# Attention in masked half blocks of 64 tokens, with the down projection's weights prepared in the first feed-forward tile

### What is the reference?

```python
def attn(x, Wq, bq, Wdown, bdown, Wup, bup, Wout, bout):   # x: [4, 8192, 1024]
    q = x @ Wq + bq
    k, v = split((x @ Wdown + bdown) @ Wup + bup)          # latent 256, 16 heads of 64
    q = apply_rope(q); k = apply_rope(k)                   # rotation by position
    att = softmax(einsum('bthd,btgd->bthg', q, k) / 8)     # 16 x 16 over the heads of ONE token
    return einsum('bthg,btgd->bthd', att, v).reshape(B, T, D) @ Wout + bout

def ffn(x, w_gate, w_up, w_down):                          # int32 weights, scale 1/127
    return (silu(x @ wg.T) * (x @ wu.T)) @ wd.T            # hidden 3072

x = x + layernorm(attn(layernorm(x)))
x = x + layernorm(ffn(layernorm(x)))
```

### Which lines change?

Tokens of a 128-token block are split by parity into two halves. A step of attention is done for 64 tokens at a time (a "pair" of slots, 64 pairs): 16 score products of 64 x 64 (4 tokens x 16 heads on both sides, a mask of 4 added rows), two of them stacked on the 128 partitions. A row of scores is 64 wide where it was 128. One maximum, one sum, one reciprocal, one multiply and one copy serve a pair; the value products are 32 matmuls of 32 columns for a pair, where it was 16 of 64 columns. The stages of a pair lie further apart in slots, and the lists of jobs, of layer norms and of loads are placed anew. Loads of x and stores of y are split in two by token parity. GpSimd prepares the 48 gate and up blocks in the attention pass, one per 2.8 slots (before, 72 blocks, one per 1.9 slots), and the 24 down blocks after it, in buffers of the feed-forward stage (which lie over the later output buffer), while the first tile's gate and up steps run; their stores are issued by the queue that issues the weight pieces.

```diff
...
 SLOTS = 16
+NPAIR = PER_CORE // 64
 NSLOT = SLOTS * TILES
 LEAD = 4
 XT_SLOT = {0: 13, 1: 14, 2: 14, 3: 15}
-LN1_STAT = {0: 6, 1: 8, 2: 10, 3: 12}
-PROJ = {0: ["L0", "Q0"], 1: ["L1"], 3: ["V0", "V1", "Q1"], 4: ["V2", "V3", "Q2"],
-        5: ["V4", "V5"], 6: ["V6", "V7"], 7: ["K0", "K1", "Q3"],
-        8: ["K2", "K3", "Q4"], 9: ["K4", "K5"], 10: ["K6", "K7"],
-        11: ["Q5", "Q6"], 12: ["Q7"]}
+LN1_STAT = {0: 1, 1: 10, 2: 12, 3: 13}
+LN1_LOAD_AT = {0: -2, 1: 0, 2: 7, 3: 11}
+PROJ = {0: ["L0"], 1: ["L1", "Q0"], 2: ["V0", "V1", "Q1"], 3: ["K0", "K1"],
+        4: ["K2", "K3"], 5: ["V2", "V3", "Q2"], 6: ["V4", "V5", "Q3"],
+        7: ["K4", "K5"], 8: ["K6", "K7"], 9: ["V6", "V7", "Q4"], 10: ["Q5"],
+        11: ["Q6"], 12: ["Q7"]}
 NV = 6
...
+        dp_st = ExitStack()
+        pinb = sbuf(dp_st, "pinb", [128, 4, 4, 256], BF16)
+        poutb = sbuf(dp_st, "poutb", [128, 2, 5, 256], BF16)
+        dp_st.close()
...
-        def prep_slot(i):
-            return -14 + (i * 19) // 10
-
         PREP_STEP, PREP_STORE = {}, {}
-        for i in range(NPREP):
-            PREP_STEP.setdefault(prep_slot(i), []).append(i)
-            PREP_STORE.setdefault(prep_slot(i) + 1, []).append(i)
+        for i in range(NPREP_A):
+            at = -14 + (i * 28) // 10
+            PREP_STEP.setdefault(at, []).append(i)
+            PREP_STORE.setdefault(at + 1, []).append(i)
...
+                    vb = {3: 0, 6: 1, 7: 2, 10: 3}.get(s)
                     if vb is not None:
                         B = 4 * T + vb
-                        sp.wait_ge(S["vst%d" % (B % 2)], 16 * (B // 2 + 1))
+                        sp.wait_ge(S["v_job"], V_COUNT[JOB_AT[("V", T, 2 * vb + 1)]])
+                        for G in range(2):
+                            sp.dma_start(
+                                vt_s[B, G].rearrange("g t j d -> (t j) g d"),
+                                v_tm[64 * G:64 * G + 64, B % 2, :].rearrange(
+                                    "p (g d) -> p g d", d=64)
+                                ).then_inc(S["vst%d" % (B % 2)], 16)
+                    vb = {5: 0, 8: 1, 11: 2, 14: 3}.get(s)
+                    if vb is not None:
+                        B = 4 * T + vb
+                        sp.wait_ge(S["vst%d" % (B % 2)], 32 * (B // 2 + 1))
                         if B >= NV:
-                            sp.wait_ge(S["p_av"], 4 * (B - NV) + 4)
+                            sp.wait_ge(S["p_av"], 2 * (B - NV) + 2)
                         sp.dma_start(v_sb[:, B % NV, :, :],
-                                     vt_s[B].rearrange("g (t j) d -> (g t) j d", t=8)
+                                     vt_s[B].rearrange("q g t j d -> (q g t) j d")
...
+                    if t == 0 and k == 24:
+                        sp.wait_ge(S["pout0"], prep_stored(NPREP - 2))
+                        sp.wait_ge(S["pout1"], prep_stored(NPREP - 1))
                     if not (t == 0 and k < 2):
                         piece(PIECES * t + k)
+                    if t == 0 and 5 <= k < 21:
+                        for i in range(3 * (k - 5) // 2, 3 * (k - 4) // 2):
+                            down_store(NPREP_A + i)
...
+            for i in range(NPREP_A, NPREP_A + 3):
+                gp.dma_start(pinb[:, i % 4, :, :], ffw_r[i]).then_inc(S["pin%d" % (i % 4)], 16)
+
+            def down_prep(i):
+                q, o = pinb[:, i % 4, :, :], poutb[:, i % 2, :, :]
+                gp.wait_ge(S["pin%d" % (i % 4)], 16 * (i // 4 + 1))
+                if i >= NPREP_A + 2:
+                    gp.wait_ge(S["pout%d" % (i % 2)], prep_stored(i - 2))
+                gp.tensor_tensor(o[:, 0:4:3, :], q[:, 1:3, :], q[:, 0:4:3, :], ALU.subtract)
+                gp.tensor_tensor(o[:, 1:3, :], q[:, 0:2, :],
+                                 q[:, 3:4, :].broadcast_to([128, 2, 256]), ALU.add)
+                gp.tensor_tensor(o[:, 4, :], q[:, 0, :], q[:, 2, :],
+                                 ALU.add).then_inc(S["g_prep"], 1)
+                if i + 3 < NPREP:
+                    if i >= NPREP_A + 1:
+                        gp.wait_ge(S["pout%d" % ((i - 1) % 2)], prep_stored(i - 1))
+                    gp.dma_start(pinb[:, (i + 3) % 4, :, :], ffw_r[i + 3]
+                                 ).then_inc(S["pin%d" % ((i + 3) % 4)], 16)
...
+            for i in range(NPREP_A, NPREP):
+                down_prep(i)
...
-                if 0 <= n < NSLOT:
-                    T, q = divmod(n, SLOTS)
+                if n % 2 == 0 and 0 <= n < NSLOT:
+                    P = n // 2
+                    T, q = divmod(P, 8)
                     if q == 0:
                         for nm in ("shK0", "shK1", "mkK"):
                             pe.wait_ge(S[nm], 16 * (T + 1))
-                    if q % 4 == 0:
-                        pe.wait_ge(S["mkQ%d" % (q // 4)], 16 * (T + 1))
-                    if n >= 3:
-                        pe.wait_ge(S["a_exp"], n - 2)
-                    for g in range(4):
-                        c0 = 8 * (4 * q + g)
-                        mm = pe.matmul(psap[:, n % 3, g * 128:(g + 1) * 128],
-                                       qab[0:72, T % 2, 4 * q + g, :, :].rearrange(
-                                           "p c t -> p (c t)"),
-                                       kab[0:72, T % 2, :, c0:c0 + 8],
-                                       start=True, stop=True)
+                    if q % 2 == 0:
+                        pe.wait_ge(S["mkQ%d" % (q // 2)], 16 * (T + 1))
+                    if P >= 2:
+                        pe.wait_ge(S["a_exp"], P - 1)
+                    for g in range(8):
+                        r, j = divmod(8 * q + g, 16)
+                        for a in range(2):
+                            c0 = r * 128 + a * 64 + j * 4
+                            mm = pe.matmul(
+                                psap[64 * a:64 * a + 64, P % 2, g * 64:g * 64 + 64],
+                                qab[0:68, T % 2, 8 * q + g, :, :].rearrange(
+                                    "p c t -> p (c t)")[:, a:128:2],
+                                kab[0:68, T % 2, :, c0:c0 + 4],
+                                start=True, stop=True)
                     mm.then_inc(S["p_s"], 1)
                 for J in js[0:1]:
                     job(J)
-                m = n - 2
-                if 0 <= m < NSLOT:
-                    pe.wait_ge(S["v_p"], m + 1)
-                    if m % 2 == 0 and m >= 2:
-                        pe.wait_ge(S["v_pt"], m // 2)
-                    for g in range(4):
-                        c0 = (m % 2) * 512 + g * 128
-                        tr = pe.transpose(psbf[:, 3, c0:c0 + 128],
-                                          pex[:, m % 3, g * 128:(g + 1) * 128], ident)
+                P = (n - 5) // 2
+                if n % 2 == 1 and 0 <= P < NPAIR:
+                    pe.wait_ge(S["v_p"], P + 1)
+                    if P >= 1:
+                        pe.wait_ge(S["v_pt"], P)
+                    for k in range(4):
+                        tr = pe.transpose(psbf[:, 3, k * 128:(k + 1) * 128],
+                                          pex[:, P % 3, k * 128:(k + 1) * 128], ident)
                     tr.then_inc(S["p_t"], 1)
                 for J in js[1:2]:
                     job(J)
-                m = n - 4
-                if 0 <= m < NSLOT:
-                    B = m // 4
-                    pe.wait_ge(S["v_pt"], m // 2 + 1)
-                    if m % 4 == 0:
+                P = (n - 7) // 2
+                if n % 2 == 1 and 0 <= P < NPAIR:
+                    B = P // 2
+                    pe.wait_ge(S["v_pt"], P + 1)
+                    if P % 2 == 0:
                         pe.wait_ge(S["vld%d" % (B % NV)], 16 * (B // NV + 1))
-                    if m % 2 == 0 and m >= 2:
-                        pe.wait_ge(S["a_av"], m // 2)
-                    for g in range(4):
-                        j = (m % 4) * 4 + g
-                        for par in range(2):
-                            c0 = (m % 2) * 512 + g * 128 + par * 64
-                            o0 = ((m % 2) * 4 + g) * 64
-                            mm = pe.matmul(psap[par * 64:(par + 1) * 64, 4, o0:o0 + 64],
-                                           v_sb[:, B % NV, j, :],
-                                           pT[:, (m // 2) % 2, c0:c0 + 64],
-                                           start=True, stop=True)
+                        if B >= 1:
+                            pe.wait_ge(S["a_av"], 2 * B)
+                    for k in range(4):
+                        for a in range(2):
+                            for par in range(2):
+                                for G in range(2):
+                                    out = psap[64 * par:64 * par + 64, (4, 2)[G], :].rearrange(
+                                        "p (c a j t) -> p c a j t", c=8, a=2, j=8)
+                                    c0 = k * 128 + a * 64 + par * 32
+                                    mm = pe.matmul(
```

(152 more changed lines are left out.)

145 lines of the change are left out of this document (67 added, 78 removed).

### Where does the old version spend its time?

How to read it: one execution, slowest core, us unless ns; L and a number is a source line. 1 busy time by engine, 2 the same in 40 slices (tenths; PEclk the granted TensorE clock), 3 DMA queues, 4 the chain that set the end, 5 groups by cost and what they waited for, 6 DMA issues and landing times.

```text
span 1784.3 us, 27884 instructions; the slowest of 8 cores (1762.4 to 1784.3 us)
## 1 busy us (share of the span) xinstructions
PE 1416.7 (79%) x7853; PEld 656.3 (37%) x8000; DVE 1260.9 (71%) x1984; ACT 725.0 (41%) x1490; POOL 583.8 (33%) x746
## 2 busy tenths in 40 slices
PE   0737768777877766339998989998899989899994
PEld 0213433334434333124443434443344434344442
DVE  1238887788778778457877778885777766788844
ACT  1316465664646454224442234431254422344312
POOL 1444575757566665210001440001420002500006
PEclk9959899998988886659999989999999989899997
DMA  8878787878878794434444575444764435754445
GB/s 163 173 180 191 182 198 201 211 192 215 204 181 195 169 215 136 143 120 154 145 169 150 188 256 192 155 154 155 253 218 153 157 110 214 261 193 145 145 148 186
DMA packets 214021, 319.86 MB, mean 179 GB/s; under 512 B 115616, under 2 KB 149408, under 8 KB 213536
## 3 DMA queue, kind: packets, MB, share of 16 engines
q1 hardware_dynamic: 202784, 293.42, 51.6%
q0 software_dynamic: 11088, 24.65, 10.2%
HBM read 259.30 MB, written 74.97 MB: 187 GB/s over the span
## 4 chain that ended last, share of the span: by engine, by line
PE 58%; DVE 16%; DMA 9%; issue 8%; POOL 3%; ACT 2%; SPq 2%; DVEq 1%; POOLq 0%; ACTq 0%
PE ps L654 32%; PE ps L714 11%; PE ps L544 5%; PE ps L551 3%; DMA yld<-y_s 3%; PE ps L521 2%; DMA xin<-x 2%; DMA qab<-cb_mask 2%; DMA kab<-kab 1%; DVE stF L885 1%; DVE nmx L927 1%; DVE ob L908 1%; DVE v_tm L899 1%; DVE hs L994 1%; PE ps L577 1%
## 5 line engine op out<-in xcount | busy, mean ns | idle before, releaser
L654 PE MATMUL ps<-xS,ring 128*128 128x512 bf16 x1881 | 461.5, 384 | 29.3 <-DVE cd L1113 18.0
L654 PEld LDWEIGHTS ps<-xS,ring 128*128 128x128 bf16 x1920 | 176.3, 98 | 284.5 <-issue 113.1
L714 PE MATMUL ps<-ring,hs 128*128 128x512 bf16 x939 | 217.2, 388 | 12.1 <-DVE hs L994 10.9
L413 POOL TENSOR_SCALAR mvF<-mvF 128x1 f32<-128x1 f32 x32 | 24.7, 773 | 590.9 <-DVE mvF L888 589.6
L654 PE MATMUL ps<-xB,ring 128*128 128x512 bf16 x752 | 199.7, 386 | 0.8
L756 ACT ACTIVATE pex<-ps,nmx 128x128 bf16<-128x128 f32 x512 | 170.2, 376 | 53.8 <-DVE nmx L927 47.7
L592 PE MATMUL ps<-ident,pex 128*128 128x128 bf16 x512 | 55.6, 238 | 122.8 <-DVE pT L949 61.5
L830 ACT COPY gpost<-ps 128x512 f32<-128x512 f32 x96 | 56.2, 586 | 229.2 <-PE ps L654 228.9
L942 DVE TENSOR_TENSOR pex<-pex,smx 128x512 bf16<-128x512 bf16 x128 | 132.5, 1035 | 14.6 <-DVE smx L939 1.7
L714 PEld LDWEIGHTS ps<-ring,hs 128*128 128x128 bf16 x960 | 94.7, 100 | 125.9 <-issue 22.7
L544 PE MATMUL ps<-xlnT,w_q 128*128 128x512 bf16 x503 | 135.9, 418 | 1.9 <-DVE v_tm L899 1.2
(11 more groups left out here) (94 smaller groups left out, 2340.2 us busy)
## 6 DMA issues: line engine op xcount, KB each, us to landing
ring<-gu_s SPq DMA_DIRECT2D x96, 896.0 KB, 4.7
ring<-dn_s SPq DMA_DIRECT2D x48, 896.0 KB, 4.7
pin<-ffw_r POOLq DMA_DIRECT2D x72, 256.0 KB, 5.7
xin<-x SPq DMA_DIRECT2D x32, 512.0 KB, 6.8
xres<-x SPq DMA_DIRECT2D x32, 512.0 KB, 6.1
y_s<-ob SPq DMA_DIRECT2D x32, 512.0 KB, 4.6
yld<-y_s SPq DMA_DIRECT2D x32, 512.0 KB, 5.3
yres<-y_s SPq DMA_DIRECT2D x32, 512.0 KB, 6.3
```

Of the source, the lines that this page charges most:

```text
L654: mm = pe.matmul(psap[:, bank, :], ring[:, g % NRING, w0:w0 + 128], rhs, start=(k == 0 and M not in ("M7", "M6")), stop=(k == 3), skip_gro ...
L714: mm = pe.matmul(psap[:, bank, :], lhsT, ring[:, g % NRING, r * 512:(r + 1) * 512], start=(c == 0 and M not in ("M7", "M6")), stop=(c == 1 ...
```

### How long did it take before?

| | before |
|---|---|
| time, median of 3 runs | 1787.26 us (1782.72 to 1787.51) |
| profiled execution, slowest core | 1786.1 us, span 1784.3 us |
| spans of the 8 cores | 1762.4 to 1784.3 us |
| busy over the span | PE 79%, DVE 71%, ACT 41%, POOL 33% |
| matmuls / weight loads | 7853 / 8000 |
| DMA | 214021 packets (115616 under 512 B), 319.86 MB |

### What did the forecast say?

TensorE was to become the attention pass's bound, at 4.35 us a step with imperfect overlap. 1787 us less 83 for the shorter steps, plus 16 for late queries and feed-forward stalls, gave 1720 us, range 1680 to 1765.

### Did it help?

Run time went down by 2.5%.

The changed kernel takes 1743.57 us (median of 4 runs) against 1785.89 us for the kernel before on the same chip: a ratio of 0.9751, 95% interval 0.9714 to 0.9788. That is 42 us or 2.5% less; I had forecast 1720 us. The profiled execution took 1735.97 us, span 1734.4 us. (The ratios leave out executions in which one die ran at a lower clock; the medians count every run.)

The account below looks back on a forecast made before the run.

Parts of the forecast that it names:

- The size of the gain in the pass: Attention pass: steps fall from 5.0 to 4.35 us, which over 128 steps is 83 us less.
- late queries: Attention tile starts: shorter steps leave the masked queries' transfer less time, costing some 8 us over eight tiles.
- the step to start from: Attention pass before the change: a step takes 5.0 us, from 60 normalisations in 300 us.
- TensorE's work per step: Attention pass: rises to 3.9 to 4.0 us from 3.7 to 3.8; value products may add 0.3 us, transposes halve.
- The slow case: Attention pass: 16 score, 32 value products don't overlap, 0.1 us each; step about 5.4 us, kernel 1850 us; slower 0.07.
- 61 us of its work removed: Attention pass, VectorE: half of multiply, row maximum and transposed-tile copy goes; 4.0 us a step become about 3.0.
- The relief by moving the preparation: Attention pass: less weight preparation there relieves its transfers; no size was given.
- What the move costs in the feed-forward stage: First feed-forward tile: stores of 24 down-projection blocks share the weight pieces' queue; 8 us of stalls allowed.

### Why was the prediction right, and where it was not?

The prediction was 1720 us with a range of 1680 to 1765, and the measured time is 1743.6: the direction and the range held, the gain was 42 us where 67 were forecast. The kernel got faster because the attention pass got shorter: its scores took 527 us, where they had taken 599. With the half blocks alone, and all weight preparation left in the pass, the kernel took 1757.6 us against 1788.7, so the half blocks bring 31 us (26 to 38 by the interval of the ratio); with the move of the down-projection preparation alone it took 1787.2 us, nothing beyond the measurement; both together bring some 42 to 45 us.

Point by point:

- **The size of the gain in the pass** was forecast as 83 us less 8 us for late queries, 75 us, and measured as 72 us, with 6 us more before the first score product. That near agreement is luck: three errors cancelled. The forecast went from 128 steps of 5.0 us, 640 us, to 128 of 4.35 us and 8 us of waits, 565 us. The pass before was 599 us, 41 us less than assumed. The pass after, without its waits for late queries, was 456 us where 557 were assumed, 101 us less; and these waits were 71 us where 8 were added, 63 us more.
- **The first: the step to start from.** The 5.0 us were read between 300 and 600 us, in the middle of the pass. Over the whole pass a step took 599/127 = 4.7 us; from 600 to 718 us, where less and less is left to project, about 4.2 us. So 4.35 us a step over the whole pass would have brought about 46 us, not 83.
- **The second: TensorE's work per step.** The prediction had it rise from 3.7 or 3.8 us to 3.9 or 4.0, because the value products become twice as many matmuls, and took TensorE as the new bound at 4.35 us a step. It fell to 3.4 us from 300 to 600 us; in the whole pass TensorE was busy 397 us, where it was 447. The transposes halved as expected, from 0.84 to 0.41 us for 64 tokens. But the 32 narrow value products took 0.45 us, where the 16 wider ones took 0.66, and the 16 narrow score products, which had no term in the sum, 0.48 us (15.9 us for 33), where 8 wide ones took 0.86 (25.7 us for 30). From its first start to the next matmul's the burst of 32 value products takes 0.36 us, less than the 0.43 us of 1024 columns in wide matmuls: narrow ones run beside each other. The slow case that the prediction named, 0.1 us for each, was far off: it was 0.014 us for a value product. Without the waits for queries a step of the changed kernel takes (527 - 71)/126 = 3.6 us.
- **The third: the late queries.** The prediction allowed 8 us for them; TensorE waited 71 us, where it was 17. It is the largest thing that the change gave away. With the last query projections and the transfers of the queries and their masks one or two steps earlier, and no work changed, this wait fell to 4 us and the kernel took 1699.0 us, 45 us less. The reason given for the cost was right, shorter steps leave a fixed chain of transfers less time, but it was priced from the longest wait in one stretch (2.5 us); over the whole pass the longest before was 8.0 us. The chain from the first issue of the queries to the landing of the masks takes about 17 us in the one that was followed, and has to be held against the steps it is given, three of 3.6 us.
- **VectorE.** The prediction counted 61 us of its work removed in 60 steps as what frees the pass, half of three operations. The copy of the transposed tile fell from 20.4 to 12.6 us for 60 steps and the multiply from 61.6 to 40.1 (its mean rose from 1027 to 1338 ns), so these three gave 49 us; over the whole pass VectorE was busy 348 us, where it was 476. But putting 121 us of work back cost 20 us (1763.5 us), and 22 us in the kernel with the earlier queries (1721.3 against 1699.0), both give or take 11 us. So in the changed kernel that much VectorE work is worth some 20 us. That the rest of the half blocks' gain is TensorE's cheaper products and the greater distance between dependent operations is argued, from the 122 us that TensorE waited for VectorE in the softmax chain before and 32 after; no run separates these two.
- **The relief by moving the preparation** was named but got no term in the sum. With half blocks the scores take 36 us less for it (563 against 527 us), and the kernel about 14 us. Leaving out the arithmetic of the 24 blocks in the pass took only 7 us off it and 2 us off the kernel, so by exclusion most of it is their transfers and the waits for them (transfer share 0.86 to 0.87 with them, 0.77 without); no run left out the transfers alone. In the kernel before, whose steps were longer, the move took 24 us off the pass and the way to it and cost 24 us behind it (medians of the eight cores).
- **What the move costs in the feed-forward stage** was allowed 8 us. It was 13 us in the first tile's gate and up steps (154 to 167), of which 7 are TensorE's waits for weight pieces, and 8 us ahead of them (84 to 93). Of these 8, 3 are four loads of the attention's output on the path (21.0 us in all, 18.1 with the preparation left in the pass); the rest is open. The stage's start came 9 us later for the half blocks too (75 to 84), as their last step is finished later: a term that was not in the sum at all. Against 8 us forecast, 30 us were given back there.

So the forecast missed mainly behind the pass. In the profiled execution, at 1736 us 16 over the forecast, the pass and the way to it came out 3 us better than forecast and the two stretches behind it 22 us worse. The median over the runs is 8 us higher still.

### What carries over to other kernels?

When steps get shorter, list the chains whose length doesn't shrink with them, above all transfer upon transfer in a queue in order, and compare each with the number of steps it has: here one such chain cost as much as the whole change brought (45 us against 42), and starting it one or two steps sooner cost nothing. Price narrow matmuls by the busy time of their group divided by the count, or better by the time from a burst's first start to the next matmul, and not by the duration listed for one. Take the length of a step from the whole pass, not from its middle. Work moved out of a stretch pays only if the stretch is short of what it used; the same move was worth nothing with long steps and about 14 us with short ones.

### What did the hardware show unexpectedly?

32-column matmuls with 64 x 64 weights, on alternating quarters of the array, keep TensorE busy for 0.014 us each while one is listed with 185 ns; 64-column ones on two halves take 0.030 us (15.9 us for 528). A burst of 32 or of 16 of them, 1024 columns, moves TensorE on by 0.36 or 0.38 us; 1024 columns in 512-column matmuls take 0.43 us (1.73 us for 8).

VectorE operations with two inputs in on-chip memory got slower beside GpSimd's arithmetic. In the first feed-forward tile the product of two such inputs, before and after the preparation was moved beside it (group rows: busy us, mean ns, idle before), first before (790 to 945 us):

```profile
L1033 DVE TENSOR_TENSOR hb<-gpost,sg 128x2048 bf16<-128x2048 f32 x11 | 25.1, 2284 | 0.0
```

and after (730 to 897 us):

```profile
L1091 DVE TENSOR_TENSOR hb<-gpost,sg 128x2048 bf16<-128x2048 f32 x11 | 35.1, 3195 | 0.0
...
L504 POOL TENSOR_TENSOR poutb<-pinb 128x512 bf16<-128x512 bf16 x22 | 28.5, 1296 | 4.2 <-DMA dn_s<-poutb 3.7
```

From 2284 to 3195 ns, while operations that read one input from the accumulators (683 ns) stayed the same. The slowdown is uneven: of the 11, the shortest still took 2284 ns, the median 2528 and the longest 5882. The Trainium skill, SBUF — State Buffer, Who interferes with whom, says that a VectorE instruction with two SBUF inputs contends with a GpSimd instruction that reads SBUF; these rows agree. In the attention pass the broadcast multiply ran 1532 ns with all preparation in it and 983 ns with the arithmetic of the down blocks left out. TensorE's listed wait for the product in the first feed-forward tile was 4.8 us, 3.0 us before.
